# Where forty rank bodies stand around the placing of an attention's columns: 13 ahead and 20 beside, not 8 and 25

**Profiler page.** How to read it: one execution, slowest core, us unless ns; L and a number is a source line. 1 busy time by engine, 2 the same in 40 slices (tenths; PEclk the granted TensorE clock), 3 DMA queues, 4 the chain that set the end, 5 groups by cost and what they waited for, 6 DMA issues and landing times.

```text
span 8008.1 us, 89353 instructions
## 1 busy us (share of the span) xinstructions
PE 5162.7 (64%) x24982; PEld 3162.6 (39%) x24982; DVE 4254.9 (53%) x9659; ACT 2291.6 (29%) x5880; POOL 4076.6 (51%) x4199
## 2 busy tenths in 40 slices
PE   5356666577877726666666665666666566666658
PEld 1133333355555514444444343333433333333335
DVE  6665555455555514455555554555555455555553
ACT  0035545344444411222222222222222122222221
POOL 2345555555566570355555545555555455555520
PEclk9578888677777757777877787788788777778879
DMA  3010000223322200333333333333333333333320
GB/s 113 15 31 18 19 18 20 59 80 82 81 80 80 79 24 14 110 100 100 104 97 99 102 89 103 105 105 104 106 106 105 89 99 101 100 100 102 101 67 16
DMA packets 444940, 624.91 MB, mean 78 GB/s; under 512 B 97035, under 2 KB 330197, under 8 KB 444500
## 3 DMA queue, kind: packets, MB, share of 16 engines
q0 software_dynamic: 187648, 457.52, 20.9%
q1 hardware_dynamic: 250100, 159.14, 6.9%
q10 hardware_dynamic: 6754, 2.96, 0.2%
HBM read 556.32 MB, written 62.94 MB: 77 GB/s over the span
## 4 chain that ended last, share of the span: by engine, by line
PE 28%; DVE 16%; issue 13%; another core or an unknown queue 11%; ACT 3%; DVEq 2%; DMA 0%; SPq 0%; POOL 0%; ACTq 0%; POOLq 0%
PE banks L1145 15%; DVE acc_mem L1658 6%; DVE z_mem L1799 5%; PE banks L1175 4%; PE banks L1133 2%; PE banks L1088 2%; PE banks L1078 2%; ACT z_mem L787 1%; ACT xnt_mem L677 1%; PE banks L1130 1%; DVE acc_mem L1601 1%; DVEq L1658 1%; ACT xnt_mem L686 1%; DVE z_mem L1787 1%
## 5 line engine op out<-in xcount | busy, mean ns | idle before, releaser
L602 POOL DMA_INDIRECT sort_mem<-x_d,x_mem x2568 | 2455.3, 956 | 2247.2 <-DVE z_mem L1799 1012.4
L1145 PE MATMUL banks<-z_mem 128*128 128x257 f32 x5136 | 1884.3, 500 | 1559.0 <-DVE acc_mem L1658 1141.1
L1145 PEld LDWEIGHTS banks<-z_mem 128*128 128x128 f32 x5136 | 1060.3, 238 | 2345.7 <-issue 1175.4
L1658 DVE TENSOR_TENSOR acc_mem<-acc_mem,banks 128x257 f32 x2568 | 1081.9, 421 | 868.3 <-PE banks L1145 483.7
L1799 DVE TENSOR_TENSOR z_mem<-banks,sort_mem 128x512 f32<-128x512 f32 x1284 | 826.6, 686 | 1177.1 <-remote 644.8
L787 ACT ACTIVATE z_mem<-z_mem 128x512 f32<-128x512 f32 x1284 | 768.5, 628 | 1991.8 <-DVE z_mem L1799 1505.0
L560 POOL DMA_INDIRECT recB_d<-acc_mem,sort_mem x740 | 740.0, 1000 | 821.4 <-DVE sort_mem L1390 605.2
L569 POOL DMA_INDIRECT acc_mem<-h_d,xnt_mem x808 | 815.4, 1009 | 548.5 <-PE banks L1021 331.1
L1021 PE MATMUL banks<-acc_mem,xnt_mem 128*128 128x257 f32 x1616 | 680.7, 541 | 374.0 <-issue 191.4
L979 PE MATMUL banks<-xnt_mem,acc_mem 125*128 125x512 f16 (+1 forms) x3200 | 640.7, 362 | 325.0 <-ACT acc_mem L661 160.5
L1021 PEld LDWEIGHTS banks<-acc_mem,xnt_mem 128*128 128x128 f32 x1616 | 362.5, 260 | 558.2 <-DVE acc_mem L1601 299.0
(11 more groups left out here) (342 smaller groups left out, 5671.0 us busy)
## 6 DMA issues: line engine op xcount, KB each, us to landing
x_mem<-recB_d SPq DMA_DIRECT2D x642, 68.0 KB
sort_mem<-x_d,x_mem POOLq DMA_INDIRECT x2568
x_mem<-at_d SPq DMA_DIRECT2D x428, 64.0 KB
at_d<-x_mem SPq DMA_DIRECT2D x214, 64.0 KB
acc_mem<-h_d,xnt_mem POOLq DMA_INDIRECT x808
x_mem<-x_d SPq DMA_DIRECT2D x100, 128.0 KB
acc_mem<-in_edge_attr SPq DMA_DIRECT2D x40, 312.5 KB
recB_d<-acc_mem,sort_mem POOLq DMA_INDIRECT x740
```

Of the source, the lines that this page charges most:

```text
L602: pool.indirect_dma_start(out=xg[h % XG][:, k, :], out_offset=None, in_=x_ds[l % 2], in_offset=bass.IndirectOffsetOnAxis(ap=reci[h][:, k, ...
L1145: m.matmul(bank[5 + tile % 2][:, :AC], oneh[:, Q % 2, k, :], msg[:, Q % 2, k, :], start=True, stop=True)\
L1658: v.tensor_tensor(a_, a_, bank_[:, :AC], ALU.add).then_inc(flushed, 1)
```

**Timings so far.**

| what | value |
| --- | --- |
| median of the runs | 8027.93 us |
| the profiled execution's own time | 8009.88 us |
| its span | 8008.1 us |
| PE, DVE, ACT, POOL busy | 64%, 53%, 29%, 51% of the span |
| DMA, mean over the span | 78 GB/s |
| column products (L979, 3200) | 640.7 us busy, 362 ns each |
| scatters of records (L560, 740) | 740.0 us busy, 1000 ns each |
| granted clock 1050 to 1100 us | 0.80 of full speed |

**Computes.**

```python
# stage 1: attention over the edges, grouped by row = src
v = leaky_relu(a1[row] + a2[col], negative_slope=0.01)
m = segment_max(v, row, num_segments=n)
ev = exp(v - m[row])
att = ev / segment_sum(ev, row, num_segments=n)[row]
out = segment_sum(att[:, None] * h[col], row, num_segments=n)
...
# stage 3, three layers: messages, grouped by relation and dst
ew = edge_attr @ edge_w + edge_b
msg = relu(x[src] * ew)
h_i = segment_sum(msg * rel_masks[i][:, None], dst, num_segments=n)   # i = 0, 1, 2
```

**Change tried.** Thirteen bodies are ranked ahead of the columns: five behind the first count, two behind the second, one between the halves of sort A's ranking, three behind it, one behind the node table and one before the columns. (Before: two, one, one, two, one, one.) Beside the columns the first 80 pairs carry one group each, 20 bodies, and the last 20 pairs carry none. `SCATTERED_FIRST` stays 33, and the seven bodies inside the attention are as they were. ScalarE builds six records (not four) ahead of the store of sort A's base, and the square root of the first layer norm stands before the last two of the thirteen (not before the last of eight). The store of `h_d` follows the rows of body 12 (not 7).

```diff
-RANKED_FIRST = 8
-SCATTERED_FIRST = RANKED_FIRST + PAIRS // 4
+RANKED_FIRST = 13
+RANKED_NEXT = 20
+SCATTERED_FIRST = RANKED_FIRST + RANKED_NEXT
...
             store_base(SORT_B)
-            for i in range(2, 4):
+            for i in range(2, 6):
                 make_records(i)
             store_base(SORT_A)
             act.dma_start(held[EP:, :], baseA_d).then_inc(S("held_rows"), 16)
-            for i in range(4, RANKED_FIRST - 1):
+            for i in range(6, RANKED_FIRST - 2):
                 make_records(i)
             sqrt_of_var(1)
-            make_records(RANKED_FIRST - 1)
+            for i in range(RANKED_FIRST - 2, RANKED_FIRST):
+                make_records(i)
...
-                if p % 4 == 2:
+                if p % 4 == 2 and p // 4 < RANKED_NEXT:
                     make_records(RANKED_FIRST + p // 4)
...
             count(SORT_B)
-            late_body(0)
-            late_body(1)
+            for i in range(5):
+                late_body(i)
             count(SORT_A)
-            late_body(2)
+            late_body(5)
+            late_body(6)
             looped_from(dve, 0, SORT_A["bodies"] // 2, rank_A)
-            late_body(3)
+            late_body(7)
             looped_from(dve, SORT_A["bodies"] // 2, SORT_A["bodies"], rank_A)
             split_slots()
-            late_body(4)
-            late_body(5)
+            for i in range(8, 11):
+                late_body(i)
...
             for p in range(PAIRS):
                 g = 4 * RANKED_FIRST + p
-                late_onehot(g)
+                if p < 4 * RANKED_NEXT:
+                    late_onehot(g)
                 hot_columns(2 * p, 0)
-                if p:
+                if 0 < p <= 4 * RANKED_NEXT:
                     late_product(g - 1)
                 hot_columns(2 * p + 1, 1)
-                if p:
+                if 0 < p <= 4 * RANKED_NEXT:
                     late_slots(g - 1)
                     if (g - 1) % 4 == 3:
                         late_address((g - 1) // 4)
-            late_group(4 * RANKED_FIRST + PAIRS - 1)
```

More of the change, by code:

```diff
@@ L955, in _ @@
             pe.wait_ge(S("h_read"), NT)
-            late_body(6)
+            late_body(11)
             pe.wait_ge(S("head_step"), 1)
@@ L967, in _ @@
             last.then_inc(S("head_pe"), 1)
-            late_body(7)
+            late_body(12)
             def put_columns(Q, h):
@@ L983, in _ @@
                 put_columns(2 * p, 0)
-                rank_late(4 * RANKED_FIRST + p)
+                if p < 4 * RANKED_NEXT:
+                    rank_late(4 * RANKED_FIRST + p)
                 put_columns(2 * p + 1, 1)
```

**After the run.** Run time stayed within half a per cent, up by 0.41%.

The changed kernel took 8062.82 us (median of 13 runs, 8039.24 to 8080.5) against 8028.87 us for the kernel before in the same runs. The ratio is 1.0041, with a 95% interval of 1.0027 to 1.0054: 33 us slower. The profiled execution took 8055.88 us, with a span of 8054.1 us (before: 8009.88 and 8008.1).

The account below looks back on a forecast made before the run. VectorE, ScalarE and TensorE together feed the columns, with stalls; TensorE bounds pairs without ranking. From 8028 us, 95 saved (columns, attention start) and 49 added ahead gave 7982, stated as 7980 us, 8 times in 10 between 7945 and 8012.

Parts of the forecast that it names:

- The price of the bodies ahead: Ahead of the columns: five bodies moved there cost 34 us on VectorE plus 15 us of waits and stalls, 49 us.
- Its first part: Ranking ahead of the columns: a body takes 6.8 us on VectorE, so five take 34 us.
- The other part: Ahead of the columns: 15 us added for rows queued behind attribute loads and for stalls moving along with those loads.
- the stalls that it knew: Beside the columns: VectorE starts nothing for 11.2 us in nearly every body, read as instructions or operands held behind the attribute load.
- The columns: Placing the attention's columns: twenty pairs without ranking, then bounded by TensorE, fall from 190 to about 116 us, 74 us less.
- The start of the attention: End of the columns: with the last body's scatter out of the gathers' way, the attention starts about 21 us sooner.
- The way to the other side: Ahead of the columns: five bodies with stalls and row waits cost 125 us against 95 gained, 8058 us; slower: chance 0.05.

**Why the prediction was wrong.**

The forecast was 7980 us, 49 us faster; the kernel became 33 us slower, outside the range given. The main cause: while GpSimd issues scatters, the indirect DMAs that carry records out to DRAM, VectorE and TensorE issue the instructions of their loops several times slower. Each body (2,500 edges ranked for sort B) has 20 of them. The change puts the scatters of five more bodies beside work that sets the time ahead of the placing of the attention's columns. With 247 of the 260 scatters ahead of the columns left out and all of the ranking kept, the columns began at 423.1 us, against 611.0 and 609.9 us in two profiles of the changed kernel, and the kernel took 7839.79 us where the changed kernel beside it took 8046.41.

- **The price of the bodies ahead (forecast 49 us, measured 134.8).** This step failed. Its first part was right: a body costs 6.6 us of VectorE, five cost 33 us. The other part, 15 us for waiting rows and for stalls that move along with the attribute loads, came to 102 us, and had the wrong cause. It can be summed stage by stage from the traces. The second count (sort A's, a loop of 80 one-hots on VectorE and 80 products on TensorE) grew from 72 to 133 us (+60.4), sort A's ranking by 18.7 and the layer norm with the node table by 22.8 us. With one scatter a body in place of 20 the same three stages were 100.4, 38.4 and 48.9 us shorter than in the changed kernel: more than the change had added, since the scatters of the first eight bodies had slowed them too.
- **What the slowness hangs on.** It is not the five bodies in a row. With the third body's scatters held back until the second count was done, the same five bodies stood ahead of the count, and it ended at 210.7 us and not at 285.6. It is not the loops alone: with the count written out it still ended at 270.2 us. It is not the attribute loads: none was issued from 205 to 255 us, when TensorE ran 10 products in 50 us. It is not TensorE's clock: that was 1.00 in these 50 us, and the way from the count to the end of sort A's ranking took 151.3 us at a granted clock of 0.50 and 150.1 at 1.00.
- **Timing moves most of the slowness.** In the kernel before, with every scatter held back until the second count was done, the count ended 39.7 us sooner and the ranking after it took 39.9 us longer; the columns started at 478.6 us against 476.2, and the ratio of the times was 1.0008 (0.9982 to 1.0033). In the changed kernel, with only the scatters from the third body on held back, the count ended 74.9 us sooner and 50.3 of it was lost again in the ranking. The rest stayed: the columns began 25.1 us sooner, and the ratio to the kernel before was 1.0002 (0.9982 to 1.0021) and not 1.0041. With the count and the ranking written out in place of loops it was 0.9995 (0.997 to 1.002).
- **The trace before had shown it.** A ranked body was priced by itself, from 126 to 133 us, just as the scatters began. In the 50 us behind it one-hots of 0.42 us stood 0.7 to 4.9 us apart until the scatters ended, and then ran at a third of a us each. The forecast has no term for this. It put the stalls that it knew, those beside the columns, down to attribute loads. Those loads do stand beside the stalls, but 2 of the 25 had no scatters behind them, and there VectorE did not stall.
- **The columns (forecast 74 us less, measured 56 and 71 us in two profiles).** Right in mechanism. A pair without ranking took 5.46 us (an estimate of 5.8 had been made), so twenty took 109 us. The other eighty were 40 us for each body where 37.9 had been read from one interval; before, the mean was 38.8.
- **The start of the attention (forecast 21 us sooner, measured 22).** Right. The first gather stood 24.0 us behind the writing of its indices and stands 1.9 us behind it now, as the last body's scatters are long over.
- **The way to the other side came near by luck.** It said 8058 us, from 125 us for the five bodies: stalls of 11 us that all go along, and 7 us of waiting for rows. The 134.8 us measured were made of other things, so the match of the numbers is luck. It was given a chance of 0.05, since the scatters were not counted as a cost.

The sum as measured: 134.8 later at the columns, 56 less in them and 22 less behind them make 56.6 us at the first gather. Of these 46 us are left at the end of this profiled execution, and 33 us in the medians. Where the rest is regained was not followed, and two profiles of the same code differ by 22 us of span, so it may be no more than that.

What in a scatter slows the other engines is open. The kernel with one scatter a body leaves out the issuing and the traffic together, so it doesn't part the two. The Trainium skill (SBUF — State Buffer, section "SBUF: two separate sides") says that inside the engine side only the port pair that VectorE and GpSimd share causes contention, and that TensorE never waits on anyone there. By that rule TensorE's own issue gaps (120.0 us in 60 times, ahead of the weight loads of the second count in the changed kernel) need another cause than that port. The Trainium skill (Runtime: NRT & Kernel Launch, section "Instruction fetch mechanics") says that the sequencers fetch their code by DMA in blocks, and that a taken branch out of the window makes a fetch. Slow fetching would suit the gaps of several engines at once, and the loop that suffered more than straight code. The changed kernel's trace speaks against it: it lists no packet of the instruction queues from 155 to 281 us, while the loop was slow, and 12 from 100 to 620 us. The trace with the count written out lists none from 155 to 270 us either. Whether a trace lists every fetch is not shown.

**What to carry to other kernels.**

Price work that is moved together with all that it triggers: here each body moved brought 20 indirect DMAs from GpSimd, and they cost the engines beside them 14.5 us on average over the thirteen bodies, and some 20 us for each of the five that moved, where the body's own ranking costs 6.6 us. Before moving work into a stretch that looks idle, look for a loop whose pace changes in the middle, as the second count's did when the scatters ended: it runs both with and without the neighbour, and says more than a mean. The same goes for a stall that is put down to a cause: look for the cases where the cause is there and the stall is not. And if a cost follows a neighbour, delaying the neighbour mostly moves the cost: here all of it came back in one kernel, and two thirds in the other.

**What the runs showed of the hardware.**

- Scatters of 128 rows of 136 bytes, issued every 1.26 us, used 6% of the DMA engines' time and moved 14 GB/s, and yet cut a loop of VectorE and TensorE from 80 one-hots in 26 us to 15 instructions in 50 us.
- The slowing does not start with the first scatter. In the changed kernel VectorE ranked four bodies at full pace from 126 to 153 us with the scatters already under way, and the gaps set in at 156.5 us, some 4 us into the count's loop. In the kernel before they set in at 138.5 us, 5 us into the loop and 11 us behind the first scatter. They outlast the last scatter, by 13 us in the changed kernel (255.8 to 268.8 us) and by 5 us in the kernel before (179.4 to 184.1 us).
- The gaps are stepped: in the count's loop they are often 1.7, 2.4, 3.1, 4.5 or 5.2 us, and with the count written out 0.3, 1.0 or 1.7 us.
- The instructions themselves keep their length: a one-hot of the count takes 0.42 us in the middle of the gaps and 0.41 us with no scatter about. What grows is the time between them.
- Beside the columns of the kernel before, an attribute load went with a stall of 7 to 14 us in the 23 cases in which scatters followed within 10 us, and with none in the two in which they did not.
